# Second layer of the unit ahead and item product placed in front of the row transposes on TensorE

## The edit

In each unit TensorE's second layer of the unit ahead and the item product, with the wait for the ReLU that lets the bank `p_h0` be written, stand ahead of the wait for rows and the transposes; they stood behind them. The other engines' programs are the same.

```diff
             def pe_unit(t, g, s, unit, rows_landed, count, scores_free=None):
 
+                layer1(1 - s, g)
+
+                pe.wait_ge(relu0_done[1 - s], g + s)
+                pe.sem_inc(pe_passed, 1)
+                nc.tensor.matmul(p_h0[:, :].rearrange("p (k b) -> p k b", k=HALF), w_item[:, :],
+                                 itemT[0:D, bass.ds(t * P, P)].unsqueeze(1).broadcast_to([D, HALF, P]),
+                                 start=True, stop=False)
                 pe.wait_ge(product_ready[1 - s], g + s)
                 pe.wait_ge(rows_landed, count)
                 for k in range(HALF):
                     last = nc.tensor.transpose(p_T[:, k * P:(k + 1) * P],
                                                hist[:, unit, 2 * k:2 * k + 2, :].rearrange("p c d -> p (c d)"), identity[:, :])
                 last.then_inc(transposed[s], 1)
-                layer1(1 - s, g)
-
-                pe.wait_ge(relu0_done[1 - s], g + s)
-                pe.sem_inc(pe_passed, 1)
-                nc.tensor.matmul(p_h0[:, :].rearrange("p (k b) -> p k b", k=HALF), w_item[:, :],
-                                 itemT[0:D, bass.ds(t * P, P)].unsqueeze(1).broadcast_to([D, HALF, P]),
-                                 start=True, stop=False)
                 if scores_free is not None:
                     scores_free()
                 layer2(1 - s, g)
```

## What the kernel has to compute

```python
hist = hist_W[history_seq]                       # 1024 x 200 x 64
t = i_emb[:, None, :]; tb = jnp.broadcast_to(t, hist.shape)
feat = jnp.concatenate([hist, tb, hist * t, hist - t], axis=-1)
h = jax.nn.relu(feat @ aW0 + ab0)                # 64 wide
h = jax.nn.relu(h @ aW1 + ab1)                   # 32 wide
scores = (h @ aW2 + ab2)[..., 0]
scores = jnp.where(history_seq == 0, -1e9, scores)
w = jax.nn.softmax(scores, axis=-1)
pooled = jnp.einsum('bl,bld->bd', w, hist)
x = jnp.concatenate([u_emb, i_emb, c_emb, d_emb, user_dense, item_dense, pooled], axis=-1)
h = jax.nn.relu(x @ mW0 + mb0); h = jax.nn.relu(h @ mW1 + mb1)
return jax.nn.sigmoid((h @ mW2 + mb2)[..., 0])
```

## The kernel as it stood

| | before |
|---|---|
| median of 3 runs | 547.97 us (547.64 to 548.57) |
| the profiled execution | 550.44 us, span 548.7 us |
| mean granted TensorE clock | 0.879 |
| PE, DVE, ACT, POOL busy | 461.1, 310.1, 174.6, 390.7 us |
| chain that ended last | POOL 41%, PE 22%, issue 21%, DVE 7%, DMA 3%, ACT 2% |
| 393 row fetches (L521) | 371.9 us busy, 122.0 us idle before them |

### One profiled run, no edit

The page is one execution under the profiler, slowest core; times in us unless marked ns, Lnnn a source line. Parts: engine busy times, 40 slices in busy tenths (PEclk is TensorE's granted clock), DMA queues, the critical chain, the costliest instruction groups (busy, mean ns, idle before and its releaser), DMA issues.

```text
span 548.7 us, 8259 instructions
## 1 busy us (share of the span) xinstructions
PE 461.1 (84%) x1705; PEld 252.0 (46%) x1706; DVE 310.1 (57%) x1027; ACT 174.6 (32%) x421; POOL 390.7 (71%) x427
## 2 busy tenths in 40 slices
PE   1647899998899879988999889988986889969685
PEld 1517545444455445444455435544452445434334
DVE  8562467656776577656555575457734742534432
ACT  5112143432333234432334242323322223324221
POOL 7677777777777777777777777777777777777600
PEclk9957999998999999999699995899797756978955
DMA  5921111111111111111111111111111111111100
GB/s 87 64 30 29 26 31 28 29 28 27 27 27 28 28 26 26 27 27 27 26 27 27 28 27 26 28 28 27 26 28 28 27 26 27 28 28 26 25 1 0
DMA packets 20436, 15.52 MB, mean 28 GB/s; under 512 B 13197, under 2 KB 13697, under 8 KB 20385
## 3 DMA queue, kind: packets, MB, share of 16 engines
q0 software_dynamic: 13120, 13.46, 15.6%
q1 hardware_dynamic: 6833, 1.59, 1.5%
q10 hardware_dynamic: 432, 0.01, 0.0%
HBM read 15.00 MB, written 0.00 MB: 27 GB/s over the span
## 4 chain that ended last, share of the span: by engine, by line
POOL 41%; PE 22%; issue 21%; DVE 7%; DMA 3%; ACT 2%; POOLq 1%; DVEq 1%; ACTq 0%; SPq 0%
POOL hist L521 38%; PE p_h L826 3%; PE p_h L852 3%; PE p_score L833 3%; PE p_h L859 3%; PE p_h L861 2%; PE p_score L870 2%; PE p_misc L890 2%; DMA features<-in_L_rec_item_W,ids_clamped 1%; POOL features L507 1%; DVE weighted L1333 1%; DMA hist<-in_L_rec_hist_W,index_head 1%; POOL features L514 1%; PE p_T L845 1%; DVE pooled L1337 1%
## 5 line engine op out<-in xcount | busy, mean ns | idle before, releaser
L521 POOL DMA_INDIRECT hist<-in_L_rec_hist_W,index_head x393 | 371.9, 946 | 122.0 <-issue 118.6
L1359 DVE TENSOR_TENSOR productT<-p_T,itemT 128x512 f32<-128x512 f32 x56 | 38.7, 692 | 94.6 <-ACT histT L641 54.1
L833 PEld LDWEIGHTS p_score<-w,h 64*128 64x128 f32 x456 | 64.7, 212 | 45.1 <-issue 28.4
L826 PE MATMUL p_h<-h,w 128*64 128x512 f32 x114 | 68.6, 687 | 14.3 <-ACT h L646 14.1
L861 PE MATMUL p_h<-productT,w_product 128*128 128x512 f32 x112 | 66.8, 682 | 6.8 <-DVE productT L1359 6.7
L859 PE MATMUL p_h<-histT,w_hist 128*128 128x512 f32 x112 | 71.6, 724 | 0.0
L852 PE MATMUL p_h<-itemT,w_item 64*128 x112 | 71.4, 721 | 0.0
L833 PE MATMUL p_score<-w,h 64*128 64x2 f32 x456 | 64.7, 261 | 2.8 <-ACT h L625 2.8
L845 PE MATMUL p_T<-identity,hist 128*128 128x128 f32 x224 | 37.7, 294 | 28.0 <-DMA hist<-in_L_rec_hist_W,index_head 18.7
L1333 DVE TENSOR_TENSOR weighted<-hist,p_e 128x512 f32<-128x512 f32 x57 | 60.9, 1068 | 0.0
L635 ACT ACTIVATE p_e<-unit_scores,neg_max 128x9 f32<-128x9 f32 x57 | 15.5, 272 | 113.3 <-DVE neg_max L1325 113.3
(11 more groups left out here) (180 smaller groups left out, 440.2 us busy)
## 6 DMA issues: line engine op xcount, KB each, us to landing
hist<-in_L_rec_hist_W,index_head POOLq DMA_INDIRECT x393, 2.5
history<-in_r_history_seq SPq DMA_DIRECT2D x1, 800.0 KB, 5.0
features<-in_L_rec_user_W,ids_clamped POOLq DMA_INDIRECT x8
features<-in_L_rec_item_W,ids_clamped POOLq DMA_INDIRECT x8, 6.6
mw<-in_L_rec_mW SPq DMA_DIRECT2D x1, 128.0 KB
extra_index<-index_head SPq DMA_DIRECT2D x8, 0.1 KB
hist<-extra_rows SPq DMA_DIRECT2D x8, 4.0 KB
features<-in_r_user_dense SPq DMA_DIRECT2D x1, 100.0 KB
```

Source lines behind the costliest of these rows:

```text
L521: pool.indirect_dma_start(hist[:, unit, k, :], None, hist_W, bass.IndirectOffsetOnAxis(ap=index[:, k:k + 1], axis=0),).then_inc(semaphore, 16)
L826: nc.tensor.matmul(p_h1[0:2 * A1, :], w1[:, :], h0[:, s, :], start=True, stop=True).then_inc(layer1_done[s], 1)
L833: last = nc.tensor.matmul(p_score[:, s * UNIT + 2 * k:s * UNIT + 2 * k + 2], h1[:, s, k * P:(k + 1) * P], w2[:, :], start=True, stop=True)
L1359: nc.vector.tensor_tensor(productT[:, s, :].rearrange("p (k b) -> p k b", k=HALF), p_T[:, :].rearrange("p (k b) -> p k b", k=HALF), itemT[ ...
```

## Forecast, written ahead of the run

GpSimd's fetches carry the chain, with the TensorE, ScalarE and VectorE loop nearly without slack: 548 us before, plus 48 delay, minus 8 slack, plus 4 in six-unit tiles, minus 2 for the last unit gives 590 us, range 571 to 605.

## On the chip

Change in run time: +26.6%.

The changed kernel takes 697.42 us (692.1 to 707.13, 4 runs) against 548.27 us (547.64 to 548.9) of the kernel before: 1.266 times as long, 95% interval 1.259 to 1.272. The profiled execution is the one of 707.13 us, 1.4% above the median, so its totals are a little larger than those of the median run. Runs more than 1.5% above the fastest of the same kernel are left out of the ratios and their intervals and kept in the medians, so a ratio can differ a little from the quotient of two medians.

A forecast was written before the change was run, and what follows sets the result against it.

The forecast's parts named there:

- 548 + 48 - 8 + 4 - 2 us: Kernel before, delay in four eight-unit tiles, slack given back there, delay in four six-unit tiles, last unit's gain; 590 us.
- 1.5 us in the mean unit: Mean delay over 32 units of the first four tiles, 48 us; 2.1 us where the third layer waits, less elsewhere.
- No slack in the loop: TensorE, ScalarE and VectorE's loop has nearly no slack, above all in eight-unit tiles; it frees buffers that limit GpSimd's lead.
- The way by which the forecast named 546 us: More loop slack than waits show, GpSimd fetching without gaps, only the last unit's gain left; any faster outcome was given 6%.
- the 8 us that the sum gave back for it: Slack in the first four tiles, of eight units each, absorbs about 8 us of the 48 us delay.
- The order on ScalarE: Copy of transposed rows precedes the second layer's ReLU, for which the third layer waits; it starts 2.1 us later.
- The size of the longer chain: Delay of 48 us in eight-unit tiles, less about 8 for slack, plus about 4 in six-unit tiles.
- The gain of the last unit: Units waiting for rows gain 0.8 us net, twice that at half clock; only the last unit's, about 2 us, counts.
- side remark: In a row-waiting unit, 2.1 us of matmuls leave, 1.3 us of copy and ReLU enter; net gain doubles at half clock.

## Looking back

### Why the prediction was wrong

The direction was right, the size was not: 590 us, with a range to 605 us, was forecast, and the changed kernel took 697.4 us.

**The main cause.** TensorE's granted clock fell, because the change makes TensorE idle in every unit. TensorE now waits 1.25 to 1.4 us in a unit for ScalarE (76.8 us in all, 2.8 before), and the mean granted clock went from 0.88 to 0.75, with long stretches at the lower of the two levels, 1.2 GHz: 16 of the 55 spans from one first-layer ReLU to the next had a clock of 0.50 to 0.52, against 2 in the kernel before. The same 1705 matmul instructions were busy for 565.0 us in place of 461.1. When the gap was filled with two repeated item products in each unit, with the order between the engines as in the change, only 2 such spans were left, the clock was 0.944 and the kernel took 605.9 us. Those products can by themselves only add work and delay, so the idle time costs the changed kernel at least 91.5 us through the clock. How much of the 149 us over the kernel before that makes is an estimate, since the filled kernel's clock is above that kernel's 0.879: by 6.7 us for each 0.01 of clock, the slope between executions of the kernel with one repeated product (633.1 us at 0.857, 679.0 at 0.789), the fall from 0.879 to 0.75 is about 86 us, some three fifths. The growth of the matmuls' busy time, 103.9 of the 156.6 us by which the profiled execution's span is longer, points the same way. The rest, some 63 us by this estimate, goes to the longer chain between the engines. Whether the clock answers to the waits themselves or to TensorE's lower share of busy time was not told apart.

**The step that failed.** The prediction's sum of 548 + 48 - 8 + 4 - 2 us priced the longer chain as delay alone, 1.5 us in the mean unit, with every matmul at its former length. It had a term for the delay and put at nothing, without a reason, what TensorE's idle time does to all matmuls around it; by the estimate above that is about 86 us. The trace of the kernel before held a warning: from 60 to 240 us, where its transposes hardly waited (1.2 us in all), it ran at clocks of 0.97 to 1.00, while the stretch from 420 to 480 us, in which they waited 9.1 us, 5.8 of them for rows to land, had 0.70. A unit without other work took 5.8 us before. In the changed kernel one at a clock of 0.52 took 12.4 us, and the shortest, at 0.89, 8.2 us (from one first-layer ReLU to the next). The Trainium skill, "TensorE: Matmul & The Clock Gate", section "A second HAM failure mode: psum-queue depth-cycling", tells of a kernel whose clock swings between the two levels because TensorE idles briefly and often between groups of matmuls; this case's trace agrees, with gaps of 1.25 to 1.4 us in each unit and slices of the span granted from 0.5 to 0.9.

**No slack in the loop: not contradicted, its size not measured.** The prediction said that the fetches by GpSimd and the loop of the other engines run nearly level, and that a longer loop holds the fetches up through the buffers. The second part is shown: GpSimd's waits for freed buffers rose from 0.9 to 123.0 us, and no transpose waits for rows any longer (28.0 us before). The way by which the forecast named 546 us, that there was more slack than the waits showed, did not come true; but a loop that gets 149 us longer would have used up a larger slack as well, so the 8 us that the sum gave back for it are not tested.

**The order on ScalarE: right, in units at the full clock.** The prediction put the third layer 2.1 us later, because the second layer's ReLU stands behind the copy of the transposed rows. At the full clock the third layer starts 3.94 us behind the second layer in place of 1.96 us, 1.98 us later. With that ReLU put in front of the copy, the wait fell from 76.8 to 0.8 us and the kernel took 607.0 us.

**The size of the longer chain: not contradicted, not measured alone.** The prediction had 42 us net. The kernel with the gap filled is 57.2 us slower than before, but that is neither the chain alone nor an upper bound for it: its third layer comes another 0.49 us later in a unit than the change alone has it, and its clock is 0.944 where the kernel before had 0.879. If about 86 of the 149 us are the clock, some 63 are left for the chain, an estimate as rough as that one. Nor is ScalarE's order all of it: with the second layer's ReLU in front of the copy, 60 us were still lost at a clock of 0.82 to 0.84. VectorE waited 170.7 us for the copy (54.1 before), so its sorting and its maxima came later. How those 60 us divide between waiting and clock was not separated.

**The gain of the last unit: void.** The prediction took off 2 us because a unit that waits for its rows gets shorter. In the changed kernel no unit waits for rows. Its side remark, that the gain of 0.8 us would be twice that at half the clock, was reckoned wrongly as well: the two matmul pairs get longer there (1.94 and 2.07 us), copy and ReLU on ScalarE do not (0.60 and 0.67 us), so by these rows it would be about 2.7 us.

**Parts do not add.** The second layer alone ahead of the transposes cost 31 us (577.1), the item product alone 53 us (600.0), with two executions of each that lie 15 and 20 us apart; both together cost 149 us. With either part alone the clock was 0.84 to 0.88; only with both did it go to 0.75.

### What to carry to other kernels

Before work is moved ahead of a wait, look at which engine takes over behind that wait: here what hid beneath the other work was the copy and the ReLU of the next engine, and moving TensorE's work forward uncovered them. When a new wait falls on TensorE in a loop that was dense, price it twice, once as time and once with the matmuls at the lower clock. A run in which the gap is filled with harmless matmuls shows whether the clock hangs on it, and what it costs at least. It doesn't split the loss exactly, because it can lift the clock above that of the kernel before, as here.

### What was unexpected of the hardware

Waits of 1.25 to 1.4 us in units of 8 to 12 us went with a granted clock of 0.75; with the wait for the second layer's ReLU gone or shortened it was 0.79 to 0.88, and with the gap filled 0.944. Adding 112 matmul pairs of 1.0 to 1.1 us made the kernel 91.5 us faster. The clock also varied between executions of one program, 0.789 to 0.857 with one repeated product in the gap, and the time followed it there by 6.7 us for each 0.01. Whether the chip answers to the gap itself or to how busy TensorE is over the unit was not told apart, since the filling changes both.
